# Ternary weights thresholded and scaled in one VectorE step per row group, fewer transfers issued by ScalarE, steps interleaved anew

## The edit

The multiply by the scale moves from GpSimd (a step named spread, which is gone) into VectorE's comparison: in place of one tensor_tensor over all row groups there is one tensor_scalar per group, with half and scale as per-partition scalars, 18 for the first weights and 9 for the second. GpSimd's multiply by the signs is issued as 4 parts of 576 columns. ScalarE issues ident_in and the four window weights; consts_in and delta_small_in go to SyncE. The strings that weave the steps are all new.

```diff
-        "gpsimd": "spread.0 apply.0 spread.1 apply.1 taps.0 taps.1 taps.2 taps.3"},
+        "gpsimd": "apply.0 apply.1 taps.0 taps.1 taps.2 taps.3"},
 MERGE = {
     "tensor": (
-        "03032023102310300130203013032312030120313001230210120102313010132311231231022013201230100132000213131120310210"
...
+        "12132132013103021313120321302310132223012013213211310203133221021323131200320113100122033101302230332233032202"
...
     "scalar": (
-        "0300332ss2210ss3ssw100sw3031ss0w23013200321123301w210300012300112230310303111231210202132023310112313131021022"
...
+        "121132233sssss1s0w100s321s313s1232032100ww302112330w2213112110331323221002323111203110332001023201303223202003"
...
     "vector": (
-        "w00013330223211201300233003301ww3ww20wwwwww213001200002331100230013330233wwwww33130000112233033111122221100001"
...
+        "w01113322213002301211321133012330123201132ww00233ww0ww1111w2211333322220ww33w1122w33122wwww3211001133221330000"
...
     "gpsimd": (
-        "0321ww0033w0w13120w2www100321331102221230231002211330123113300221133001302221302"),
+        "12301w31232w1ww3201w0w31120332203002103021002213130123112230032211332003102031"),
 }
...
         def cut(m):
             def step():
                 dve.wait_ge(*st.done("vector", f"half.{m}"))
-                nc.vector.tensor_tensor(absolute[m], absolute[m], wide(half, m), ALU.is_gt).then_inc(st.vector[0], 1)
+                for r in range((R1, R2)[m]):
+                    mm = nc.vector.tensor_scalar(absolute[m][:, r, :], absolute[m][:, r, :], half[m][:, r:r + 1], scale[m][:, r:r + 1], ALU.is_gt, ALU.mult)
+                mm.then_inc(st.vector[0], 1)
             return step
...
     def gpsimd(pool):
-        def spread(m):
+        def apply(m):
             def step():
                 pool.wait_ge(*st.done("vector", f"cut.{m}"))
-                nc.gpsimd.tensor_tensor(absolute[m], absolute[m], wide(scale, m), ALU.mult).then_inc(st.gpsimd[0], 1)
-            return step
-
-        def apply(m):
-            def step():
-                pool.wait_ge(*st.done("gpsimd", f"spread.{m}"))
                 pool.wait_ge(*st.done("scalar", f"sign.{m}"))
-                nc.gpsimd.tensor_tensor(n[m][:, :, :], n[m][:, :, :], absolute[m], ALU.mult).then_inc(st.gpsimd[0], 1)
+                signs, sizes_of = n[m].rearrange("p r d -> p (r d)"), absolute[m].rearrange("p r d -> p (r d)")
+                for k in range(4):
+                    part = slice(576 * k, 576 * k + 576)
+                    mm = nc.gpsimd.tensor_tensor(signs[:, part], signs[:, part], sizes_of[:, part], ALU.mult)
+                mm.then_inc(st.gpsimd[0], 1)
             return step
...
         @block.sync
-            mem.issue(nc.sync, "x_in0 x_in1 x_in2 x_in3 window_in quant_in0 context_in quant_in1 bias_in routed_in delta_taps_in delta_in quantised_in")
+            mem.issue(nc.sync, "x_in0 x_in1 x_in2 x_in3 consts_in quant_in0 context_in quant_in1 bias_in delta_small_in routed_in delta_taps_in delta_in quantised_in")
...
         @block.scalar
-            mem.issue(nc.scalar, "ident_in consts_in delta_small_in")
+            mem.issue(nc.scalar, "ident_in window_in")
```

More of the change, by code:

```diff
@@ L84 @@
     "tensor": (
-        "03032023102310300130203013032312030120313001230210120102313010132311231231022013201230100132000213131120310210"
-        "212211223232212333c10123132c32cc2c302310213c0ccc12013213012013013203213132032101132130302301322021301301301301"
-        "0302121132332101002130210301312031220132101232310210323012310123120312012100323023322032232322000"),
+        "12132132013103021313120321302310132223012013213211310203133221021323131200320113100122033101302230332233032202"
+        "2321013003002012000123012c0101c0ccc02103123cccc012012301301201230123233131203201112122032001233032132132132132"
@@ L88 @@
+        "0103030202203123231120010231310302012022012302130130123021303223010200323022200003313313131311111"),
     "scalar": (
-        "0300332ss2210ss3ssw100sw3031ss0w23013200321123301w210300012300112230310303111231210202132023310112313131021022"
-        "22223101c0132132cg32cc2ccc3c0c213c0ccccc1cc2310120130323211303210131203230132021301300131032012321012301032110"
-        "12301303120233201223101211213320003030223220322"),
+        "121132233sssss1s0w100s321s313s1232032100ww302112330w2213112110331323221002323111203110332001023201303223202003"
@@ L92 @@
+        "030002231230120cg101c0ccccc0cc213ccccc0ccc12301012012323313210210312120320123032132133210201303203021202131302"
+        "02120201032103130133021322200022330003333111111"),
     "vector": (
-        "w00013330223211201300233003301ww3ww20wwwwww213001200002331100230013330233wwwww33130000112233033111122221100001"
-        "12201220010123000000112231333223111121333033333301111011100000000022221012132221222222111111211112132222232222"
-        "233233333333gggcccgggggggggggggggggggggccccccccc0022ccc1133iiiiiiiiiiiiiiiiiiiiiiiiiiiiiiiiiiiiiiiiiiiccciiiii"
@@ L96 @@
-        "iiiiiiiiiiiiiiiiicccccc01102233i1iii0iiiiiiiii3iii1iii112iiiiii3ii3i3ii0i1iiiii00iiiiii2iii322iiiiiiiiiii0iiii"
-        "iiii2130111333000111113113333233000000011211220013310033222220221130111131221220011332111121330330003032203310"
-        "033333122221211200001102222222333323332222220000000"),
+        "w01113322213002301211321133012330123201132ww00233ww0ww1111w2211333322220ww33w1122w33122wwww3211001133221330000"
+        "22111130012033110331031111112200223302031333332232022222213000003233333333233000320000002221111122222220011111"
@@ L99 @@
+        "010000000000ggggggggggggggggggggggggcccccccccccc0022113ii3iiiiiiiiiiiiiiiiiiiiiiiiiiiiiiiiiiiiiiiiiiiiiiicccci"
+        "iiiiiiiiiiiiiiicccccccc00112233ii1ii302iiiiiii1iiiiii11iiiiii2ii220i301330iiiiiiiiiiiiiii2iiiiiiiiiiiiiiiiiiii"
+        "0iii3213221211303322222202003333311111221133000002002113200210012230133022132223002112233000002223033322003111"
+        "100003103333323322222200000001113111113333331111111"),
     "gpsimd": (
-        "0321ww0033w0w13120w2www100321331102221230231002211330123113300221133001302221302"),
+        "12301w31232w1ww3201w0w31120332203002103021002213130123112230032211332003102031"),
@@ L1607, in preparation @@
     T.bias_placed = placed, 16 * 5
-    wide = lambda s, m: s[m][:, :].unsqueeze(2).to_broadcast([128, (R1, R2)[m], (128, 256)[m]])
     def sync():
@@ L1731, in taps @@
             return step
-        return {f"{name}.{m}": f(m) for m in range(2) for name, f in (("spread", spread), ("apply", apply))} | {f"taps.{k}": taps(k) for k in range(4)}
+        return {f"apply.{m}": apply(m) for m in range(2)} | {f"taps.{k}": taps(k) for k in range(4)}
     return {"scalar": scalar, "vector": vector, "gpsimd": gpsimd, "sync": sync}, {"scalar": sizes_scalar}
```

## The program it belongs to

```python
x = x + window_attention(layernorm(x), ...)          # 16 heads, window of 64
x = x + cross_attention(layernorm(x), ctx, mask, ...)
x = x + routed_ffn(layernorm(x), ...)                # 8 experts, 2 taken
x = x + gated_delta(layernorm(x), ...)               # conv of 4 taps, 16 heads of 64
x = x + biased_cross_attention(ctx, layernorm(x), ...)
x = x + ternary_ffn(x, ...)

def _bit_quant(W):                                   # on the weights of the last one
    scale = clip(mean(abs(W), axis=-1, keepdims=True), 1e-05, None)
    w_q = clip(round(W / scale), -1.0, 1.0) * scale
    return W + stop_gradient(w_q - W)
```

## Where the time went without the edit

| | before |
|---|---|
| time, median of 3 | 421.61 us |
| the profiled execution | 422.47 us |
| span of the profiled execution, slowest core (3) | 420.6 us (others 412.1 to 419.4) |
| PE (TensorE) busy | 330.5 us, 79% |
| DVE (VectorE) busy | 306.1 us, 73% |
| ACT (ScalarE) busy | 191.1 us, 45% |
| POOL (GpSimd) busy | 109.6 us, 26% |
| GpSimd's multiply by the scale, line 1714 | 2 times, 4034 ns each |
| mean granted clock of TensorE, core 3 | 0.88; 0.63 from 200 to 260 us |
| transfers | 12.00 MB; the 16 DMA engines 95% busy from 20 to 40 us |
| TensorE busy from 260 to 420 us | 149.9 of 160 us |

### Its profile

How to read it: one execution, slowest core, us unless ns; L and a number is a source line. 1 busy time by engine, 2 the same in 40 slices (tenths; PEclk the granted TensorE clock), 3 DMA queues, 4 the chain that set the end, 5 groups by cost and what they waited for, 6 DMA issues and landing times.

```text
span 420.6 us, 7179 instructions; the slowest of 8 cores (412.1 to 420.6 us)
## 1 busy us (share of the span) xinstructions
PE 330.5 (79%) x2829; PEld 246.9 (59%) x2829; DVE 306.1 (73%) x668; ACT 191.1 (45%) x391; POOL 109.6 (26%) x96
## 2 busy tenths in 40 slices
PE   0697389689999999996003059999999999899994
PEld 0425138567987774452001026999656987679994
DVE  4267989787676565949999969956796358986735
ACT  0466437247767424682204034322335445568930
POOL 2000712588431110498101003014220071201000
PEclk9999869899999999998756559555799999999999
DMA  6799800000000000000100000000000000000000
GB/s 170 205 261 166 234 0 4 2 0 2 2 4 0 2 0 2 0 1 0 38 0 0 0 0 4 4 0 2 0 0 3 2 3 1 2 2 2 2 1 27
DMA packets 11117, 12.00 MB, mean 29 GB/s; under 512 B 3350, under 2 KB 8774, under 8 KB 11084
## 3 DMA queue, kind: packets, MB, share of 16 engines
q1 hardware_dynamic: 9420, 11.00, 10.6%
q10 hardware_dynamic: 1664, 0.54, 0.6%
HBM read 11.27 MB, written 0.27 MB: 27 GB/s over the span
## 4 chain that ended last, share of the span: by engine, by line
PE 60%; DVE 31%; issue 3%; ACTq 3%; ACT 2%; POOL 1%; DVEq 0%
PE ps L858 7%; PE ps L594 5%; PE ps L952 5%; DVE all_lanes L1098 4%; PE ps L1523 3%; PE ps L1532 3%; PE ps L264 3%; DVE delta_x L1302 3%; ACTq L152 3%; PE ps L944 2%; PE ps L878 2%; DVE delta_prod L1292 2%; PE ps L935 2%; PE ps L927 2%; PE ps L969 2%
## 5 line engine op out<-in xcount | busy, mean ns | idle before, releaser
L877 PE MATMUL ps<-delta_causal,identb 128*128 128x512 bf16 x16 | 7.4, 465 | 46.3 <-DVE delta_qk L1257 46.3
L196 POOL TENSOR_TENSOR rstd<-spread,minus_half 128x1 f32<-128x1 f32 x24 | 13.6, 567 | 79.1 <-DVE spread L189 79.0
L877 PEld LDWEIGHTS ps<-delta_causal,identb 128*128 128x128 bf16 x16 | 1.7, 108 | 54.4 <-issue 54.4
L1073 POOL TENSOR_TENSOR delta_norm<-delta_norm,minus_half 128x8 f32<-128x8 f32 x8 | 13.4, 1673 | 72.5 <-DVE delta_norm L1125 72.4
L858 PE MATMUL ps<-delta_wv,delta_xT 128*128 128x512 f32 x64 | 30.3, 622 | 0.0
L1066 POOL TENSOR_TENSOR all_lanes<-all_lanes,delta_beta 128x1024 f32<-128x1024 f32 x8 | 15.2, 1896 | 53.5 <-ACT all_lanes L1008 53.5
L1098 DVE TENSOR_TENSOR all_lanes<-ps,all_lanes 128x512 f32<-128x512 f32 x32 | 20.1, 684 | 9.8 <-PE ps L889 9.6
L1302 DVE TENSOR_TENSOR delta_x<-delta_x,delta_prod 128x30 f32<-128x30 f32 (+14 forms) x60 | 22.9, 382 | 1.9
L1244 ACT ACTIVATE delta_qk<-delta_qk 128x512 f32<-128x512 f32 x8 | 4.9, 627 | 39.3 <-DVE delta_qk L1257 39.3
L1292 DVE TENSOR_TENSOR delta_prod<-delta_x 128x30 f32<-128x30 f32 (+14 forms) x60 | 20.8, 346 | 1.9
L858 PEld LDWEIGHTS ps<-delta_wv,delta_xT 128*128 128x128 f32 x64 | 12.6, 202 | 14.5 <-issue 14.4
(11 more groups left out here) (290 smaller groups left out, 939.7 us busy)
## 6 DMA issues: line engine op xcount, KB each, us to landing
delta_wv<-in_L_attn_conv SPq DMA_DIRECT2D x4, 512.0 KB, 15.8
quant_n<-in_L_ffn_expert_w SPq DMA_DIRECT2D x1, 1024.0 KB, 7.0
early_context_wkv<-in_L_xattn_Wkv SPq DMA_DIRECT2D x1, 512.0 KB, 8.0
routed_w<-in_L_ffn_w1T SPq DMA_DIRECT2D x1, 512.0 KB, 6.2
routed_w<-in_L_ffn_w2T SPq DMA_DIRECT2D x1, 512.0 KB, 7.2
routed_w<-in_L_ffn_w3T SPq DMA_DIRECT2D x1, 512.0 KB, 7.7
early_delta_raw<-in_L_attn_WqkvT SPq DMA_DIRECT2D x2, 256.0 KB, 10.1
delta_wqk<-in_L_attn_WqkvT SPq DMA_DIRECT2D x1, 512.0 KB, 16.0
```

## Forecast, written ahead of the run

The prediction took chains through TensorE (79% busy) and VectorE (73%) as the bound, with neither busy where the change acts first; 421.6 - 6.5 (head) - 3 (half of VectorE's net gain) = 412 us, range 404 to 419.

## Timing with the edit

Run time went down by 4.6%.

The kernel after takes 403.02 us (median of 4 runs, 402.33 to 409.3) against 421.91 us before. The ratio is 0.9544, 95% interval [0.9514, 0.9575]: 19.2 us less, when applied to 421.6. Ratios leave out runs in which one die was slowed, medians of all runs don't, so this text counts by ratios; the time behind each is the ratio times 421.6 us.

The account below looks back on a forecast made before the run.

Parts of the forecast that it names:

- the head: Start of the kernel: with five ScalarE transfers instead of 16, first projection at about 7.5 instead of 14.01, 6.5 us less.
- VectorE's held instructions: VectorE beside GpSimd's scale multiply: subtract takes 4.10 and normalisation 4.08 us; removing the multiply gives about 7.5 us back.
- half of VectorE's gain: VectorE's net gain of some 6 us, counted at half (3 us) since work of other lanes fills part of it.
- the multiply that leaves GpSimd: GpSimd's multiply by the row scale, 4.03 us, twice; removing it gives about 7.5 us back on VectorE.
- the parts: GpSimd's sign multiply in four parts lets VectorE in after about 1.3 us instead of 5.01, perhaps 2 us gained.
- The fear that an earlier start runs into missing data: DMA engines 95% busy from 20 to 40 us: data may not be there yet, taking back 2 or 3 us.
- The other side: Late kernel: a lane waits or the granted clock falls longer, ending at 424 us; slower by over 0.2% had chance 0.08.

## Looking back

### Why the prediction was wrong in its size

The direction and the two places named for a gain, the head and VectorE's held instructions, were right; the size was not. Forecast were 412 us with a range of 404 to 419; measured were 403.0 (ratio 0.9544), just under the range. The main cause of the gain is the ternary work (the multiply by the scale moved into VectorE's comparison, the signs in 4 parts): with it alone, strings and transfers as before, the kernel is 11.1 us faster (ratio 0.9737), more than half of the 19.2 us. The rest is the earlier head and the new strings; leaving one part out of the finished kernel costs 5.6 us for the ternary work, 5.3 for the strings and 4.5 for the transfers.

- **The step that failed: half of VectorE's gain was written off.** The forecast counted "some 6" us net on VectorE (its terms add up to 6.5 to 7: 7.5 from the multiply that leaves GpSimd, 2 from the parts, less 2.5 to 3), took half because other lanes would fill it, and put 3 into the sum. Measured alone it is 11.1. The held time was read rightly (4.10, 5.01 and 4.08 us in place of 0.27, 0.22 and 0.35) and so was the dearer comparison (2.6 us). On the median core the stalls shrink by 6.4 and 3.7 us, the comparisons cost 2.6 more, and all of these net 7.5 us are there at the end of the window stage. VectorE has one stream for all four lanes: while one instruction in it is held, those of the other lanes stand behind it. The stalls stood in the chain that ended last, which said so already.
- **What the forecast left out: TensorE's clock behind a stall.** While VectorE was held TensorE sat idle for 3.49 us; the granted clock then read 0.56 for 6.4 us and eight matmuls took 2.08 us in place of 1.16. With the ternary work changed there is no such wait, and the clock reads 1.00. On the way from the second comparison to the end of the window stage this made 3.7 us of stall into 6.1. Another 2.8 us are won behind the first stall, where the clock stayed low on five cores before and on one with the ternary work alone; as the clock of those five had first fallen ahead of GpSimd's first multiply, it isn't shown that this is the change's. The Trainium skill, "TensorE: Matmul & The Clock Gate", section "HAM oscillation — how this bites in real kernels", tells of kernels whose idle gaps drop the clock; this trace agrees, with 3.49 us idle and 0.56 after it.
- **Why VectorE is held.** Its subtract of 16x128 ran from 44.19 to 48.29 us beside GpSimd's multiply from 44.11 to 48.15, and the cast behind it ended at 53.33, the sign multiply at 53.26. x<-x,ps, with one input in PSUM, took 0.28 us beside another such multiply. With the sign multiply cut in 4 parts, subtract and cast together took 2.8 us, with one 5.3. The Trainium skill, "SBUF — State Buffer", section "SBUF: two separate sides", states an exclusive lock on a port pair that VectorE and GpSimd share, held for the whole instruction, which VectorE wants in a two-port mode or with two SBUF inputs. The trace agrees on the length of the hold, by the ends above; in which mode VectorE's instructions ran no run here shows.
- **The head was over-counted.** Expected were 6.5 us, from 14.01 to 7.5. The first projection starts 4.8 us earlier on the median core (13.1 to 8.3): 14.01 was that of the slowest core, and the first normalised rows, 1.5 us ahead of the projection, start at 6.8 us, where 6.11 was read, the earliest of the 8 cores. The transfers alone bring 4.9 us, and leaving them out of the finished kernel costs 4.5. With the old strings and the new ternary work they bring only about 2.9, with intervals that overlap. The fear that an earlier start runs into missing data was right with the old strings, where ScalarE waits up to 5.0 us for the data of the row sizes, and the new strings remove it (0.7 us at most); how much of the shortfall is this wait isn't shown.
- **The new strings had no term in the sum.** The forecast put them at nothing because no row priced them. They bring 5.3 us on top of the other two parts (407.6 to 402.4 by ratios). With them all passes of the window scores are over at 36 us on the median core, before the comparison starts at 42; with the old strings they end at 50, behind it. That this is what makes the gain is a reading of the order, not a test. The two intervals, [0.9599, 0.9739] and [0.9514, 0.9575], are just apart. Strings and ternary work overlap: with the new strings the old ternary work costs 5.6 us, not 11.1, since only about 6 us are held (core 4), and part of that loss is a softmax multiply that waits in GpSimd's own queue until 74.61 us though its input was there at 69.7.
- **The other side.** The fall of the clock in the late stages, by which the forecast let the time end at 424 us, did not come: the median core's lead of 17 us at the end of the context stage is 16 at the end of the kernel.

Open is the lag of the slowest core. In the kernel before, cores 3 and 7 took 2.1 us for each set of window scores for which others took 1.1, and ended 5 to 6 us behind the median core; the granted clock of core 3 reads 1.00 there all the same. In the profiled runs of the other kernels it is one to three cores, with the new strings and the old transfers none in full. In the kernel after it is one, which ends only 1.2 us behind the median core. In the profiled runs the median core gains 16.5 us of span and the slowest 20.2, so some 4 us of the gain may come from there; no run isolates it. Nor is it measured what the kernel after would gain if delta_wout landed sooner, for which its slowest core waits 4.8 us.

### What to carry to other kernels

Look for instructions of VectorE that are far longer than others of their shape: if a GpSimd multiply runs beside them, count the whole excess as lost (here 7.5 us net of the dearer comparison, all of it there at the end of the stage), and read TensorE's granted clock behind the gap, since it adds its own share. A step that reads and writes all weights again on GpSimd (4.03 us, twice) is cheaper as a second operation of a VectorE step that reads them anyway (2.6 us more in all); what must stay there goes in parts, with work beside it that reads PSUM. Look at what an earlier head meets next: with the old strings ScalarE waited up to 5.0 us for data that it hadn't waited for before, so transfers and order are changed together.

### What the hardware showed that was not expected

- Eighteen comparisons of 128x128 with two operations and a scalar per row take 4.70 us, 0.26 each, and nine of 128x256 take 3.00, 0.33 each: twice the elements for a quarter more time.
- A 3.5 us wait of TensorE cost another 2.4 us in matmuls at the lower clock. The clock also fell without such a wait: on core 0 before it read 0.50 from 32 us on, behind 6 us in which TensorE was busy for 2.80 and never waited longer than 1.7 us.
- Four sign multiplies of 576 columns take 5.48 us, one of 2304 takes 5.06: the parts cost GpSimd 0.4 us and give VectorE 2.5 back.
- TensorE's matmuls can take twice their time with a granted clock that reads 1.00 (2.08 against 1.13 us for four score matmuls, core 3 before against core 5 after).
